# Four graph layers on one core: the loop over graphs written out, one subtraction moved to VectorE, the stores moved to the sync queue, a narrower low-part product

**Trace summary.** How to read it: one execution, slowest core, us unless ns; L and a number is a source line. 1 busy time by engine, 2 the same in 40 slices (tenths; PEclk the granted TensorE clock), 3 DMA queues, 4 the chain that set the end, 5 groups by cost and what they waited for, 6 DMA issues and landing times.

```text
span 1675.5 us, 33394 instructions
## 1 busy us (share of the span) xinstructions
PE 1586.9 (95%) x11212; PEld 1466.9 (88%) x11212; DVE 1051.8 (63%) x2443; ACT 799.8 (48%) x1674; POOL 601.7 (36%) x982
## 2 busy tenths in 40 slices
PE   6999989999899998999989999899998999999998
PEld 5799988989889897898978989789897898989988
DVE  4755846558565586646856477563875548655485
ACT  4543735347353463535535364353744437344373
POOL 4633136322362233522335223451235421344213
PEclk9999999999999999999999999999999999989999
DMA  3210312103111021110211111220112202122020
GB/s 126 76 52 1 102 33 71 52 1 102 40 64 51 3 99 53 51 51 26 76 57 49 49 39 63 65 81 9 63 39 78 76 1 76 39 71 70 1 77 26
DMA packets 55998, 90.55 MB, mean 54 GB/s; under 512 B 3328, under 2 KB 22400, under 8 KB 55808
## 3 DMA queue, kind: packets, MB, share of 16 engines
q1 hardware_dynamic: 47360, 79.71, 14.1%
q10 hardware_dynamic: 8448, 8.39, 1.5%
HBM read 79.70 MB, written 8.39 MB: 53 GB/s over the span
## 4 chain that ended last, share of the span: by engine, by line
PE 71%; DVE 12%; issue 7%; ACT 4%; POOL 4%; DMA 0%; DVEq 0%; SPq 0%; POOLq 0%; ACTq 0%
PE ps L803 24%; PE ps L805 22%; PE ps L804 22%; PE ps L813 3%; DVE p_lo L687 3%; POOL rstd L345 2%; DVE p_work L683 2%; ACT p_work L465 1%; DVE bn L578 1%; POOL ve L343 1%; DVE u L638 1%; DVE x L641 1%; DVE x L619 1%; DVE terms L656 1%; ACT r L434 1%
## 5 line engine op out<-in xcount | busy, mean ns | idle before, releaser
L803 PE MATMUL ps<-r_hi,a_hi 128*128 128x256 f32 (+1 forms) x2048 | 588.9, 288 | 3.6 <-DVE a_lo L709 2.0
L804 PE MATMUL ps<-r_lo,a_hi 128*128 128x256 f32 (+1 forms) x2048 | 576.7, 282 | 0.0
L805 PE MATMUL ps<-r_hi,a_lo 128*128 128x256 f32 (+1 forms) x2048 | 576.5, 282 | 0.0
L803 PEld LDWEIGHTS ps<-r_hi,a_hi 128*128 128x128 f32 x2048 | 386.3, 189 | 14.7 <-ACT si L474 3.9
L804 PEld LDWEIGHTS ps<-r_lo,a_hi 128*128 128x128 f32 x2048 | 387.0, 189 | 3.7
L805 PEld LDWEIGHTS ps<-r_hi,a_lo 128*128 128x128 f32 x2048 | 386.7, 189 | 0.0
L343 POOL TENSOR_SCALAR ve<-mv 128x1 f32<-128x1 f32 x264 | 63.8, 242 | 709.3 <-DVE mv L581 698.2
L354 POOL TENSOR_TENSOR a_lo<-adj_in,a_hi 128x1024 fp32r<-128x1024 f32 x64 | 156.5, 2445 | 264.3 <-ACT a_hi L442 264.3
L416 ACT ACTIVATE h<-x,nmr,rstd 128x256 f32<-128x256 f32 x192 | 116.2, 605 | 234.0 <-POOL nmr L348 234.0
L585 DVE TENSOR_TENSOR ht_lo<-ps,ht_hi 128x256 fp32r<-128x256 f32 x264 | 110.7, 419 | 162.6 <-ACT ht_hi L421 162.5
L683 DVE TENSOR_TENSOR p_work<-p_work,adj_in 128x512 f32<-128x512 f32 x128 | 115.9, 906 | 116.8 <-ACT p_work L465 116.2
(11 more groups left out here) (122 smaller groups left out, 3364.9 us busy)
## 6 DMA issues: line engine op xcount, KB each, us to landing
adj_in<-adjT_dram SPq DMA_DIRECT2D x128, 512.0 KB, 3.7
x_in<-x_dram SPq DMA_DIRECT2D x9, 1024.0 KB, 5.4
out_dram<-x ACTq DMA_DIRECT2D x16, 512.0 KB, 3.3
wk_raw<-wk_dram SPq DMA_DIRECT2D x2, 256.0 KB, 6.4
w_raw<-w_dram SPq DMA_DIRECT2D x1, 512.0 KB, 9.4
wk_raw<-wk_dram SPq DMA_DIRECT2D x1, 512.0 KB, 9.9
bk_raw<-bk_dram SPq DMA_DIRECT2D x1, 384.0 KB, 10.8
wq_raw<-wq_dram SPq DMA_DIRECT2D x1, 256.0 KB, 2.9
```

Source lines behind the costliest of these rows:

```text
L803: mm(out, a_hi_, b_hi, start=first, stop=False)
L804: mm(out, a_hi_, b_lo, start=False, stop=False)
L805: return mm(out, a_lo_, b_hi, start=False, stop=last)
```

**Timings so far.**

| | before |
|---|---|
| median of three runs | 1676.3 us (1674.07 to 1677.06) |
| profiled execution, its own time | 1677.33 us |
| its span, granted clock | 1675.5 us, 0.993 |
| TensorE matmul busy | 1586.9 us (95%) |
| VectorE busy | 1051.8 us (63%) |
| ScalarE busy | 799.8 us (48%) |
| GpSimd busy | 601.7 us (36%) |
| p_lo on VectorE, L687 | 128 times, mean 938 ns |
| a_lo on GpSimd, L354 | 64 times, mean 2445 ns |

**Task.**

```python
h = relu(layernorm(x)); q, k, v = (h @ Wq.T + bq), (h @ Wk.T + bk), (h @ Wv.T + bv)
w = adj * exp(q @ k.T);            x = x + (w / w.sum(2)) @ v            # layer 0
h = relu(layernorm(x));            x = x + (adj @ h) @ W1                # layer 1
h = relu(layernorm(x));            agg = adj @ h / max(deg, 1e-6)
x = x + relu(concat([h, agg]) @ W2.T)                                    # layer 2
h = relu(layernorm(x));            e = leaky_relu(sj[:, None, :] + si[:, :, None] + ab)
T = adj * exp(e); T = T / T.sum(-1)                                      # layer 3
x = x + relu(h@Wk[0]+bk[0] + (T@h)@Wk[1]+bk[1] + (T@T@h)@Wk[2]+bk[2])
```

**Change tried.** The four `Fori` loops over graphs, and the one on the sync engine, become Python loops: the code of all eight graphs is written out one after the other. The last graph leaves out the work for a next graph. `a_lo` is computed by VectorE, behind the `p_lo` of every odd step, and no longer by GpSimd. The rows are stored from the sync queue, in four pieces for the last graph. The low parts `r_lo` lose the two columns beyond 256, so that the second matmul of each `three` that had 258 columns writes 256. Semaphore increments that only marked progress in the loop are gone.

```diff
-        r_lo = [sb(f"r{k}_lo", [P, NB, RW], F32R) for k in range(2)]
+        r_lo = [sb(f"r{k}_lo", [P, NB, D], F32R) for k in range(2)]
...
+                for j, end in ((0, 4), (4, 8)) if more else ((0, 4), (4, 6), (6, 7), (7, 8)):
+                    store(i, j, end)
+
+            def store(i, j, end):
+
+                sp.wait_ge(out_done, i * NB + end)
+                sp.dma_start(out_d[i].rearrange("(j p) d -> p j d", p=P)[:, j:end],
+                             x[:, j:end]).then_inc(stored, 16)
...
-            with sp.Fori(0, B - 1) as i:
-                graph(i, True)
-            graph(B - 1, False)
+            for i in range(B):
+                graph(i, i + 1 < B)
+            sp.wait_ge(stored, 16 * (1 + 2 * (B - 1) + 4))
...
-            def split_adj(i, v):
-                mb, n = pair(v)
-                pool.wait_ge(ahi_done, i * NV + v + 1)
-                gp.tensor_tensor(a_lo[:, mb, n], adj_in[:, v % 2], a_hi[:, mb, n].bitcast(F32),
-                                 ALU.subtract).then_inc(alo_done, 1)
...
-            with pool.Fori(0, B) as i:
+            for i in range(B):
                 for v in range(NV):
-                    split_adj(i, v)
                     for j in range(2 * v, min(2 * v + 2, NB)):
                         pool.wait_ge(h_done, i * LNS + j + 1)
                         gp.tensor_tensor(x_in[:, j], x_in[:, j], bv_row[:], ALU.add).then_inc(xb_done, 1)
...
                     if what == "S":
-                        rstds(i, NEXT, int(j))
+                        if i + 1 < B:
+                            rstds(i, NEXT, int(j))
...
-            with act.Fori(0, B) as i:
+            for i in range(B):
                 right(i, 0, 0)
...
                 for what, j in LAST_ACT.split():
-                    steps[what](i, NEXT, int(j))
-                for c in range(2):
-                    act.wait_ge(out_done, i * NB + (c + 1) * BPC)
-                    act.dma_start(out_d[bass.ds(i, 1)].rearrange("b (c j p) d -> c p (b j) d", c=2, p=P)[c],
-                                  x[:, c * BPC:(c + 1) * BPC]).then_inc(stored, 16)
-            act.wait_ge(stored, 16 + 32 * B)
+                    if what == "K" or i + 1 < B:
+                        steps[what](i, NEXT, int(j))
...
+            def split_adj(i, v):
+                mb, n = pair(v)
+                if (i, v) == (0, 0):
+                    dve.wait_ge(setup_p, SETUP_P)
+                dve.wait_ge(ahi_done, i * NV + v + 1)
+                ve_.tensor_tensor(a_lo[:, mb, n], adj_in[:, v % 2], a_hi[:, mb, n].bitcast(F32),
+                                  ALU.subtract).then_inc(alo_done, 1)
...
-            with dve.Fori(0, B) as i:
+            for i in range(B):
...
                     p_split(i, t)
                     if t < 5:
                         right(i, 0, t + 3)
+                    if t % 2 == 1:
+                        split_adj(i, t // 2)
...
                 for what, j in LAST_DVE.split():
+                    if what in "SHt" and i + 1 == B:
+                        continue
...
             def three(out, a_hi_, a_lo_, b_hi, b_lo, first, last):
                 mm(out, a_hi_, b_hi, start=first, stop=False)
-                mm(out, a_hi_, b_lo, start=False, stop=False)
+                mm(out[:, 0:b_lo.shape[-1]], a_hi_, b_lo, start=False, stop=False)
                 return mm(out, a_lo_, b_hi, start=False, stop=last)
...
                 last = three(ps[:, j % ACCS, 0:width], a_hi[:, m, blk(j)], a_lo[:, m, blk(j)],
-                             r_hi[k][:, m, 0:width], r_lo[k][:, m, 0:width], m == 0, m == NB - 1)
+                             r_hi[k][:, m, 0:width], r_lo[k][:, m, 0:D], m == 0, m == NB - 1)
...
+                    if l == NEXT and i + 1 == B and what in "Tt":
+                        continue
...
-            with pe.Fori(0, B) as i:
+            for i in range(B):
                 pj(i, 0, 0)
```

More of the change, by code:

```diff
@@ L179, in gnn_program @@
         ps = ctx.enter_context(nc.psum_tensor("ps", [P, 8, CH], F32))
-        passed_sp, passed_v, passed_p = sem("passed_sp"), sem("passed_v"), sem("passed_p")
         w_loaded, w_more_loaded = sem("w_loaded"), sem("w_more_loaded")
@@ L264, in load_x @@
             def load_x(i):
-                sp.dma_start(x_in[:], x_d[bass.ds(i, 1)].rearrange("b (j p) d -> p (b j) d", p=P)
-                             if not isinstance(i, int) else
-                             x_d[i].rearrange("(j p) d -> p j d", p=P)).then_inc(x_loaded, 16)
+                sp.dma_start(x_in[:], x_d[i].rearrange("(j p) d -> p j d", p=P)).then_inc(x_loaded, 16)
             def load_adj(i, s):
                 c, pair_of = s % 8 // 4, s % 4
[L272 to L276, removed]
+                src = adjT_d[i].rearrange("(a m p) n -> a p m n", m=2, p=P)[pair_of][:, :, chunk(c)]
                 sp.dma_start(adj_in[:, s % 2], src).then_inc(adj_loaded[s % 2], 16)
@@ L283, in freed @@
                     sp.wait_ge(mul_done, i * NT + 2 * (s - 1))
-                    sp.sem_inc(passed_sp, 1)
                     sp.wait_ge(alo_done, i * NV + s - 1)
@@ L294, in graph @@
                 sp.wait_ge(res_read, i * RES + L1)
-                sp.sem_inc(passed_sp, 1)
-                load_x(i + 1 if more else i)
+                if more:
+                    load_x(i + 1)
                 for s in range(8, 16):
@@ L341, in rstds @@
                 pool.wait_ge(mv_done, i * LNS + q)
-                pool.sem_inc(passed_p, 1)
                 gp.tensor_scalar(ve[:, j:j + 1], mv[:, j, 1:2], LN_EPS, 1.0, ALU.add, ALU.mult).then_inc(ve_done, 1)
@@ L562, in _ @@
                 ve_.memset(r_hi[k][:, :, D:D + 1].bitcast(F32), 1.0)
-                ve_.memset(r_hi[k][:, :, D + 1:RW].bitcast(F32), 0.0)
-                link(ve_.memset(r_lo[k][:, :, D:RW].bitcast(F32), 0.0))
+                link(ve_.memset(r_hi[k][:, :, D + 1:RW].bitcast(F32), 0.0))
             for w in wv:
@@ L579, in stats @@
                 dve.wait_ge(bn_done, i * LNS + q)
-                dve.sem_inc(passed_v, 1)
                 ve_.bn_aggr(mv[:, j], bn[:, j]).then_inc(mv_done, 1)
@@ L882, in weigh @@
                     last = three(ps[:, j, 0:RW], p_hi[:, t % RING, blk(j)], p_lo[:, t % RING, blk(j)],
-                                 r_hi[0][:, m], r_lo[0][:, m], m == 0, m == NB - 1)
+                                 r_hi[0][:, m], r_lo[0][:, m, 0:D], m == 0, m == NB - 1)
                     if m == NB - 1:
```

**After the run.** New time over old: 0.9523, so faster.

The kernel after takes 1595.86 us (median of four runs, 1595.65 to 1596.78) against 1676.68 us for the kernel before in the same comparison: a ratio of 0.9523, 95% interval 0.9509 to 0.9536, or 81 us less. The prediction had the direction, and about half of the amount (40 us).

The account below looks back on a forecast made before the run. TensorE is busy for 95% of the span, so what ends its waits counts. The terms 24 + 3 + 5 + 7 + 1 = 40 us off 1676 give 1636 us, between 1617 and 1655.

Parts of the forecast that it names:

- the turn of the loop: Seven turns of the graph loop: written-out code has no back edge, ending TensorE's 29.1 us of issue waits; 24 + 3 us.
- GpSimd's neighbour: Weighed-sum stage: GpSimd's adjacency split beside p_lo stretches it to 2.89 us from 0.68; moving it gains 5 us.
- slow matmuls behind a gap: At the turns of the graph loop: matmuls after the gap ran slowly; 3 us to gain.
- 78 us of new work on VectorE: VectorE gets 64 splits of about 1.22 us, giving it about as much work as TensorE in the stage's second half.
- The last graph: End of the span: four t products dropped, 5.5 us, or 7 us with the transposes and a shorter last store.
- The narrower product: Two columns fewer on 1,536 matmuls at 0.45 ns a column: 1.4 us.
- The place of the store: Graph turn: with the store off ScalarE's queue, nothing else seen holds the first projections; no size of its own.
- The strongest way to the other side: VectorE, in order, delays every p_lo behind a split, 1.22 us at 64 places, ending near 1690 us; chance of slower 0.03.

**Why the prediction was half of the measured gain.**

The prediction said faster, 1636 us between 1617 and 1655; the kernel after takes 1595.86 us against 1676.68 before, 81 us less where 40 were forecast. Its mechanisms for the turn of the loop (a gap where the written-out code has no branch back) and for GpSimd's neighbour (a subtraction on GpSimd that slows VectorE's `p_lo` beside it) were right. The step that failed is the sum: two of its terms were too small, and one cause of 13 us had no term.

**The turn of the loop, forecast 24 + 3 us, is 45 us, and this is the main cause of the outcome.** With nothing changed but the loops written out, the kernel took 1632.38 us against 1677.82: 45.4 us of the 81. The forecast took the 29.1 us that the table of waits puts down to issue, and cut it to 24 for waits that would appear in the gap's place. Both steps were wrong. The idle time in such a row begins at a matmul's modelled end, and matmuls overlap: from start to start, the first gap of a turn was 2.95 us where 0.12 is ordinary. By the start times the fourteen gaps cost 31.8 us, the matmuls right behind and between them ran 10.4 us longer, and only 1.7 us came back, as a longer wait for the first `p_lo` of a graph. That makes the 40.4 us that the run with the loops alone saved at the turns (103.5 to 63.1 us); its other 4.6 us lie in other stretches, and what saved them was not separated.

The forecast's 3 us for slow matmuls behind a gap were too few against these 10.4. After three of the seven gaps the granted clock in the trace before is the lower of its two levels, 1.2 GHz, for 6.8 to 10.2 us, and 9.3 of the 10.4 us lie in these turns. They took only 4.2 us more together than three ordinary ones (15.6, 15.2 and 16.0 us against 14.2), since their second gaps and most of their waits for `p_lo` were shorter; the written-out loop runs at 2.4 GHz through all turns.

**GpSimd's neighbour, forecast 5 us, is 16 us.** With `a_lo` back on GpSimd the kernel after took 1611.63 us, 15.8 more. The forecast set 78 us of new work on VectorE against the waits and expected it to fill the stage. It didn't subtract what the same move takes away: `p_lo` falls from 120.1 to 88.1 us and `p_work` from 115.9 to 89.1, 58.8 us together. With `a_lo` back on GpSimd alone VectorE is busy for 1038.7 us, against 1049.8 in the kernel after, so the move costs VectorE 11 us net; that the kernel before has about as much (1051.8) is due in part to the work that the last graph no longer does. It also sought the gain in the 16 steps alone, where it is 5 us; 8 us lie at the turns, where the first `p_lo` of a graph is late behind a `p_work` that a GpSimd subtraction stretches (1.69 us in the second graph, and 0.68 without that neighbour). The Trainium skill, "SBUF — State Buffer", section "SBUF: two separate sides", says that a VectorE instruction with two inputs in SBUF and a GpSimd instruction that reads SBUF hold a shared port pair one at a time, for the whole instruction. The trace agrees: in the kernel before, a `p_lo` that starts 0.06 us behind a GpSimd subtraction of 2.40 us takes 2.89 us instead of 0.68.

**The progress increments had no term and cost 13 us.** With them put back, and nothing else, the kernel after took 1609.03 us, 13.2 more. The diff drops them with the loops, and they look like bookkeeping. But a wait with an increment behind it is an instruction of its own: the page counts 30161 instructions with them and 29259 without, and the trace has one before each of these steps. In the normalisation three such places stand in one chain, and TensorE waits for that chain where layer 3 begins: one normalisation there takes 2.47 us with them and 1.92 without (0.33 us of it at the three places, the rest a longer `rstd` that isn't explained), TensorE's waits for its results are 9.2 us against 1.0, and layer 2's aggregation to layer 3's takes 47.2 us a graph against 45.9. That is 10.3 of the 12.0 us by which the two spans differ. That this stretch stayed at its old length when only the loops were written out shows that the loop's own arithmetic was not the reason.

**The small terms held.** The last graph, forecast 7 us, saved 8.0 to 8.2 us: 34.4 us from the start of its last aggregation to the end before, 34.2 with only the loops written out, 26.2 after. The narrower product, forecast 1.4 us, is about 1.2: the step behind such a matmul goes from 119.8 to 119.0 ns in the mean (steps under 135 ns), times 1,536. The place of the store was given no price, and has none that can be shown: 1597.34 us with the stores back on ScalarE's queue, inside the interval.

Added up, the parts make 45.0 (loop) + 15.2 (`a_lo`) + 12.0 (increments) + 8.0 (last graph) + 1.2 (columns) + 0.3 (store) = 81.7 us of span, where the two spans differ by 81.5 (1675.5 less 1594.0): little is left for causes not named. The 8.0 and the 1.2 are read from traces; these two parts were not run by themselves.

The strongest way to the other side, VectorE delaying every `p_lo` behind a split, may have occurred in small: the last eight steps of a graph take 24.9 us with the split on VectorE and 24.3 with it on GpSimd, 5.2 us over eight graphs; the first eight steps and the turns outweigh it.

**What stays open.** The gaps come with the branch back and go with it. Their end follows the transfers of 16 KB of instructions in all fourteen cases (2.3 to 2.6 us after a transfer's start), so that the code of the loop's start had to be brought in again is the likely cause; no run changed the length of the code alone, and whose instructions a transfer carries isn't in the record. The only wait in the program at the second gap, 12 matmuls behind the first, is for the last `t_lo`, which in the fourth turn was done 7.9 us before the gap ended (849.55 against 857.48). The Trainium skill, "Advanced Engine Details and Errata", section "Control Flow Timing", gives about 108 ns for a compare and branch; as an estimate that is 0.8 us for seven turns. The trace comes near to it only for the branch that leaves the loop (83 ns); the seven that go back stand for 4.7 to 4.9 us, and the gaps of the fourth turn cost 3.0 and 2.3 us, so the measurement decides: a turn of this long loop costs far more than 108 ns.

**What to carry to other kernels.**

Where a trace shows waits on issue at a loop's back edge, price the turn from start to start of the engine that sets the end, clock included, and not by the idle time in the table of waits: here 29 us of such waits were worth 40 at the turns. When an instruction moves from GpSimd to VectorE, add its time and subtract what its old place cost VectorE's two-input instructions beside it; 78 us moved here cost VectorE 11. A semaphore increment between a wait and its instruction isn't free in a chain that another engine waits for, so dropped bookkeeping needs a term in the sum as well.

**What the runs showed of the hardware.**

A turn of the graph loop cost TensorE two gaps on issue, 2.8 to 3.1 and 0.6 to 2.3 us from start to start beyond the ordinary step, and in three of seven turns 6.8 to 10.2 us at 1.2 GHz after them; straight code of eight graphs shows neither. The branch that goes back stands in TensorE's stream for 4.7 to 4.9 us and the one that leaves the loop for 83 ns; each gap ends 2.3 to 2.6 us after a transfer of 16 KB of instructions started. An increment between a wait and an instruction delayed that instruction by about 0.1 us on VectorE (0.15 us from `bn_stats` to `bn_aggr` instead of 0.03) and on GpSimd (0.21 us from `rstd` to `nmr` instead of 0.1).

VectorE's new wait, which costs little so far, is for the adjacency loads; its waits after (us in total, times, longest):

```profile
DVE p_work L668 <- DMA adj_in<-adjT_dram: 50.2, 31, 2.4
DVE p_work L668 <- ACT p_work L456: 48.5, 54, 2.1
```

A load's buffer comes free when its split is done, and the split now stands in VectorE's own order; the waits of VectorE before have no row for a load of the adjacency.
